# Four reorderings in a fused gated cross-attention and mixture-of-experts kernel: turns, residual, value weights and value tiles, and two early quarters of the shared expert

**Profiler page.** One profiled execution on the slowest core, in us unless ns is written; L12 is line 12 of the kernel. 1 busy time (PEld: TensorE's weight loads), 2 busy tenths in 40 slices (PEclk: granted clock), 3 DMA queues, 4 the chain that ended last, 5 costly groups with the idle time before them and its releaser, 6 DMA issues.

```text
span 485.4 us, 7714 instructions
## 1 busy us (share of the span) xinstructions
PE 474.2 (98%) x2765; PEld 283.8 (58%) x2765; DVE 303.9 (63%) x565; ACT 260.7 (54%) x418; POOL 193.8 (40%) x224
## 2 busy tenths in 40 slices
PE   8999999999999999999998999999999999999995
PEld 5655423333233323334555565689799799799994
DVE  2676779999999999997564589532333333323332
ACT  2677187777777777776645400305445346344440
POOL 2730177872221111111330024513556747757433
PEclk9999999999999999999999999999999999999999
DMA  7733508766763566211122001323434434544324
GB/s 247 238 101 103 149 6 231 219 174 184 212 159 87 159 170 173 66 36 51 38 86 88 1 1 44 100 75 78 60 49 65 78 53 68 76 67 67 45 31 45
DMA packets 36789, 48.30 MB, mean 100 GB/s; under 512 B 6288, under 2 KB 29968, under 8 KB 36752
## 3 DMA queue, kind: packets, MB, share of 16 engines
q1 hardware_dynamic: 22112, 26.43, 19.4%
q0 software_dynamic: 7344, 9.84, 13.4%
q10 hardware_dynamic: 7296, 11.54, 7.3%
HBM read 30.16 MB, written 14.29 MB: 92 GB/s over the span
## 4 chain that ended last, share of the span: by engine, by line
PE 94%; DVE 2%; DMA 2%; ACT 1%; issue 0%; POOL 0%; SPq 0%; POOLq 0%
PE ps L1317 73%; PE ps L1409 13%; PE ps L1701 2%; DMA wkv_sb<-in_w_kv 2%; PE ps L1712 2%; PE ps L1734 1%; PE ps L1539 1%; PE ps L1561 1%; PE ps L1333 1%; DVE neg_max L957 0%; DVE unit_region L1131 0%; PE ps L1401 0%; PE ps L1588 0%; ACT ctx_region L783 0%; POOL out L675 0%
## 5 line engine op out<-in xcount | busy, mean ns | idle before, releaser
L783 ACT ACTIVATE ctx_region<-ps 128x512 f32<-128x512 f32 x256 | 140.8, 594 | 51.9 <-PE ps L1317 51.8
L957 DVE TENSOR_REDUCE neg_max<-ps 128x2 f32<-128x1024 f32 x128 | 151.0, 1209 | 21.3 <-PE ps L1317 19.3
L1317 PE MATMUL ps<-unit_region 96*128 96x512 bf16 (+1 forms) x512 | 128.7, 380 | 1.0 <-ACT ctx_region L783 0.5
L1317 PEld LDWEIGHTS ps<-unit_region 96*128 96x128 bf16 (+1 forms) x512 | 45.0, 98 | 101.3 <-ACT ctx_region L783 45.6
L1317 PE MATMUL ps<-unit_region,ctx_region 128*128 128x128 f32 (+1 forms) x824 | 97.4, 274 | 0.0
L1317 PEld LDWEIGHTS ps<-unit_region,ctx_region 128*128 128x128 f32 (+1 forms) x824 | 94.3, 188 | 0.7 <-DVE x_sb L1105 0.3
L675 POOL DMA_INDIRECT out<-unit_region x39 | 61.3, 1572 | 53.8 <-DMA out<-unit_region 30.9
L1317 PE MATMUL ps<-dn_region,unit_region 128*128 (+1 forms) x294 | 70.0, 381 | 0.0
L871 ACT COPY ctx_region<-up_region 128x1536 f32 x33 | 48.5, 1472 | 35.1 <-PE ps L1317 27.5
L1274 DVE TENSOR_TENSOR unit_region<-unit_region,ps 128x384 f32<-128x384 f32 x35 | 19.4, 555 | 71.2 <-ACT unit_region L888 60.5
L1317 PEld LDWEIGHTS ps<-dn_region,unit_region 128*128 128x128 f32 x294 | 53.2, 190 | 8.4 <-issue 2.8
(11 more groups left out here) (206 smaller groups left out, 467.5 us busy)
## 6 DMA issues: line engine op xcount, KB each, us to landing
up_region<-in_w_upT ACTq DMA_DIRECT2D x9, 768.0 KB, 4.5
qk_parts<-up_region SPq DMA_DIRECT2D x24, 192.0 KB, 3.0
unit_region<-qk_parts SPq DMA_DIRECT2D x24, 192.0 KB, 4.0
dn_region<-in_w_downT ACTq DMA_DIRECT2D x9, 384.0 KB, 5.4
unit_region<-up_region SPq DMA_DIRECT2D x48, 64.0 KB, 2.6
unit_region<-qk_parts SPq DMA_DIRECT2D x24, 128.0 KB, 4.1
x_rows<-rows SPq DMA_DIRECT2D x4, 512.0 KB, 2.9
out<-x_sb SPq DMA_DIRECT2D x4, 512.0 KB
```

Source lines behind the costliest of these rows:

```text
L783: nc.scalar.activation(probs[:, k % 8, :], bank(SCORE_HOME[u, k]), ACT.Exp).then_inc(exp_done, 1)
L957: nc.vector.tensor_reduce(neg_max[:, s, 2 * p:2 * p + 2], bank(2 * (p % 2), 2), AX.X, ALU.max, negate=True).then_inc(max_done, 1)
L1317: return nc.tensor.matmul(o_, w, m, start=start, stop=stop)
```

**Starting point.**

| | before |
|---|---|
| device time, median of 3 | 486.96 us (486.75 to 487.53) |
| the profiled execution, its own time | 487.09 us |
| its span, first to last instruction | 485.4 us |
| mean granted TensorE clock | 0.999 |
| PE (TensorE matmul) busy | 474.2 us, 98% |
| DVE (VectorE) busy | 303.9 us, 63% |
| ACT (ScalarE) busy | 260.7 us, 54% |
| POOL (GpSimd) busy | 193.8 us, 40% |
| PE's share of the chain that ended last | 94% |

**Reference program.**

```python
x = x + tanh(g_xattn[0]) * xattn(layernorm(x), ctx)      # x, ctx: (4, 512, 256) f32
x = x + tanh(g_ffn[0]) * ffn(layernorm(x))

def xattn(x, mem):                  # 16 heads of 16
    k, v = split(mem @ W_kv); q = x @ W_q
    return softmax(q @ k.T * 16 ** -0.5) @ v @ W_proj + b_proj

def ffn(x):                         # 8 experts, the best 2 of each row, hidden size 384
    top_logits, top_idx = top_k(x @ gate_w.T, 2)
    comb = scatter(softmax(top_logits), top_idx)
    out = sum(comb[:, e] * (silu(x @ wg[e].T) * (x @ wu[e].T)) @ w_down[e].T for e in range(8))
    return silu(x @ sg_gate.T) * (x @ sg_up.T) @ sg_down.T + out     # the shared expert, and the chosen ones
```

**Modification.** Five pieces move; no instruction of arithmetic is added or taken away.

- Head, loads: the value weights are issued ahead of tile 0 of `x` on the same queue, tile 0 gets a semaphore of its own, and VectorE takes its statistics last.
- Head, values: the value tiles and query parts of entry 3 stand one place earlier between the pairs of unit 1, so that a projection stands between the turned maxima and the first pair.
- Unit 15: VectorE adds residual 6 before it takes out unit 14's result, not after.
- Unit 15: the shared expert's first quarter stands after score visit 12, ahead of the third value product, and the second quarter ahead of the fourth, where the first one stood.
- After attention: `turn_rows(2)` stands after the shared product `(0, 1)`, `turn_rows(3)` within `(0, 2)`, and the router after it; ScalarE copies the turned rows of entry 2 after two of the shared SiLUs, not before.

```diff
+FIRST_SHARED_AT = 12
@@ SyncE's queue
-            sp.dma_start(x_sb[:, 0:1, :], x_dram[:, 0:1, :]).then_inc(x_in[0], 16)
             sp.dma_start(wkv_sb[:, :, D:2 * D], ...).then_inc(wv_in, 16)
+            sp.dma_start(x_sb[:, 0:1, :], x_dram[:, 0:1, :]).then_inc(first_x_in, 16)
@@ ScalarE
             copy_rowsT(1)
             rstd_of(3)
-            copy_rowsT(2)
...
             shared_silu(0, 0)
             shared_silu(0, 1)
+            copy_rowsT(2)
             copy_rowsT(3)
@@ VectorE
-            dve.wait_ge(x_in[0], 16 * 2)
-            ln_stats(0, 1)
+            dve.wait_ge(x_in[0], 16)
+            ln_stats(0, 1, tiles=(1, 2, 3, 0), ahead_of_last=lambda: dve.wait_ge(first_x_in, 16))
...
             for i, u in enumerate((UNITS - 2, UNITS - 1)):
+                if i:
+                    residual(len(PROJECT_AT[0]))
                 take_out(u - 1)
...
-                for n in range(len(PROJECT_AT[i])):
+                for n in range(i, len(PROJECT_AT[i])):
@@ TensorE, head
             turn_max(0, 0)
-            for p in range(TB):
-                if p:
-                    project_v(3, (p,))
-                first_pair(1, p)
+            project_v(3, (1,))
+            first_pair(1, 0)
+            project_v(3, (2,))
+            first_pair(1, 1)
+            project_v(3, (3,))
+            first_pair(1, 2)
+            first_pair(1, 3)
+            project_q(3, 0, (0,))
             first_pair(1, 4)
-            project_q(3, 0, (0,))
+            project_q(3, 0, (1,))
             first_pair(1, 5)
-            project_q(3, 0, (1,))
             project_q(3, 1, (0,))
             first_pair(1, 6)
@@ TensorE, unit 15 and after
+                if (i, k) == (1, FIRST_SHARED_AT):
+                    pe.wait_ge(first_rowsT, 1)
+                    pe.wait_ge(w_ffn_in, 16 * 2 * (E + 1))
+                    first_shared(0, 0)
...
             pe.wait_ge(attn_done, B * DC - 1)
-            pe.wait_ge(first_rowsT, 1)
             project_half(NT - 2, 0)
-            pe.wait_ge(w_ffn_in, 16 * 2 * (E + 1))
-            first_shared(0, 0)
+            first_shared(0, 1)
             pv(UNITS - 1, (UNITS - 1) % NG, TB - 1)
             pe.wait_ge(x1_done, NT - TB)
             for t in (NT - TB, NT - TB + 1, NT - 1):
                 project_half(t, 0)
-            first_shared(0, 1)
...
             turn_rows(1)
-            turn_rows(2)
             pe.wait_ge(x1_done, NT)
             shared_up(0, 1, True)
-            turn_rows(3)
-            ...
-            shared_up(0, 2, True, between=route_all)
+            turn_rows(2)
+            shared_up(0, 2, True, between=lambda: turn_rows(3))
+            for b in range(B):
+                router(b)
             turn_logits()
```

More of the change, by code:

```diff
@@ L325, in build @@
         ctx_in = [sem(f"ctx_in{b}") for b in range(B)]
+        first_x_in = sem("first_x_in")
         first_ctx_in = [sem(f"first_ctx_in{c}") for c in range(DC)]
@@ L904, in _, with ln_stats @@
             nc.vector.memset(eps_sb[:, :], EPS)
-            def ln_stats(b, n):
-                for t in range(b * TB, (b + 1) * TB):
+            def ln_stats(b, n, tiles=None, ahead_of_last=lambda: None):
+                tiles = tiles or range(b * TB, (b + 1) * TB)
+                for t in tiles:
+                    if t == tiles[-1]:
+                        ahead_of_last()
                     last = nc.vector.bn_stats(stats[:, t, :], x_sb[:, t, :])
@@ L1628, in _ @@
             turn_rows(1)
-            turn_rows(2)
             pe.wait_ge(x1_done, NT)
             shared_up(0, 1, True)
-            turn_rows(3)
-            def route_all():
-                for b in range(B):
-                    router(b)
-            shared_up(0, 2, True, between=route_all)
+            turn_rows(2)
+            shared_up(0, 2, True, between=lambda: turn_rows(3))
+            for b in range(B):
+                router(b)
             turn_logits()
```

**Estimate beforehand.** The prediction took TensorE to bound the kernel, busy 474.2 of 485.4 us. Filled idle time of 0.5 + 0.6 + 0.45 + 0.1 + 0.55 = 2.2 us gave 484.8 us, range 483.8 to 486.1 us.

**Effect.** The kernel needs nearly the same time, 0.36% less.

| | before | after |
|---|---|---|
| device time, median of 8 runs each | 486.98 us (486.66 to 487.53) | 485.24 us (485.02 to 485.85) |
| ratio | | 0.9964, 95% interval 0.9954 to 0.9974 |
| the profiled execution, its own time | 487.09 us | 485.16 us |
| its span | 485.4 us | 483.3 us |
| PE busy | 474.2 us | 473.7 us |

The kernel became 1.74 us faster. The work is the same, and so is the clock: what went is in the main idle time of TensorE, 11.2 us before and 483.3 - 473.7 = 9.6 us after. The spans of the two profiled executions differ by 0.5 us more; that stands in the busy time, whose ends are modelled, 0.44 us of it ahead of the keys of entry 1 (12.85 and 12.41 us busy).

A forecast was written before the change was run, and what follows sets the result against it.

The forecast's parts named there:

- idle time of TensorE which is filled passes to the end: TensorE's idle time at the five places passes to the end if nothing behind it waits for anything but TensorE.
- the value weights, issued a transfer earlier, give 0.5 us: Head: value projection waited 0.77 us for its weights; 0.5 us comes back, tile 0's later arrival being covered by 1.1 us.
- the value tiles among the pairs of unit 1 give 0.6 us: Unit 1's pairs: they leave TensorE idle 0.54 us; 0.6 us back, since modelled ends hide some waiting.
- VectorE's adding residual 6 first gives back all 0.45 us: Unit 15, projection 8: the 0.45 us wait for residual 6, whose projection had long been done, goes entirely.
- the two quarters of the shared expert, put earlier, give 0.1 us: Unit 15: they fill 0.26 us ahead of the third value product but uncover VectorE's last turning; 0.1 us counted.
- the turns and the router give 0.55 us: After attention: a shared product fills entry 2's 1.25 us wait, the router's result copy stays bare, some 0.7 us; 0.55 net.
- The way to the other side: After attention: ScalarE's late copy delays third turn, router and routing; TensorE waits for experts, 488.2 us; slower by over 0.2%: 0.03.

**Why the prediction was right.**

The forecast was 484.8 us, the time 485.24 us, a gain of 1.74 us where 2.2 us were forecast. The main cause of the measured outcome: TensorE sets the pace, and 1.65 us of its idle time are filled at three places, 0.54 us behind the turned maxima of unit 0, where a value projection now covers ScalarE's copy, 0.34 us in unit 15 and just behind it, and 0.77 us between the turn of entry 1's rows and the logits' turn, where a shared product now covers ScalarE's copy of these rows. To see this in a time, both kernels were also run with every second scatter-add sent to a second table, which is left out of the output. Their runs lie at two levels, and the change took the lower level from 486.83 to 485.19 us, 1.64 us. Next to nothing behind waited for anything else: the lead at the end of the head stood unchanged 162 us later, and of 1.90 us at the logits' turn 1.84 us were there at the table's products and at the last scatter-add. (These leads include 0.25 us that was there at the turned maxima; it comes from the spread of the first loads between traces.)

Step by step:

- That idle time of TensorE which is filled passes to the end. Right. The Trainium skill, Perfetto Trace Analysis, section Optimization Strategies (under Optimizing DMA Performance), says to keep the matmul engine as busy as can be and to speed up what blocks it; the trace agrees, with 98% PE busy in the span and 1.65 us of filled idle time that is 1.64 us in the time.
- That the value weights, issued a transfer earlier, give 0.5 us. This step failed: it was 0 us. The value products did start earlier (9.24 us instead of 10.09 us, medians of five traces with the new order of loads and five with the old), but the keys of entry 1 did not (14.50 us, median of the four with all statistics, and 14.52 us), nor did the turned maxima (49.13 and 49.08 us). The step counted one dependency, the first turn on the rows, with 1.1 us to spare, and took it as fixed. In fact the rows themselves moved: VectorE's statistics started 0.35 us later (medians 9.41 and 9.06 us), as tiles 1 to 3 of x landed later. And a second dependency stood close behind: the keys of entry 1 wait for VectorE's residual, which follows the rows on that engine and in the kernel before ended at 12.76 + 1.28 = 14.04 us, 14.85 - 14.04 = 0.8 us ahead of them. With the whole change, but three of the four statistics left out, the keys of entry 1 started 0.7 us earlier than with all four, the maxima stood at 48.30 us and the time was 484.24 us: once the weights come earlier, VectorE's chain from x sets the head.
- That the value tiles among the pairs of unit 1 give 0.6 us. It measured 0.54 to 0.55 us in every kernel that had them (11.24 us instead of 11.79 us from the turned maxima to unit 0's third score). All of it came from the one gap behind the turned maxima, not from the stretch of pairs.
- That VectorE's adding residual 6 first gives back all 0.45 us of the wait at projection 8. By itself, put into the kernel before, it gave 0.41 us (33.79 us instead of 34.20 us from the first projection to the turn of entry 1's rows). Inside, it was 0.62 us at projection 8, of which 0.16 us went back in a wait for GpSimd's rows of entry 0, which take 4.84 us and don't move, and 0.05 us behind it.
- That the two quarters of the shared expert, put earlier, give 0.1 us. The mechanism was named, but the sign was wrong: in the whole change with the quarters back in their old places the same interval was 33.79 us, with them early 33.87 us. So they cost 0.07 to 0.08 us in the trace, and the times (485.18 and 485.33 us) show no gain either. They save 0.32 us up to the third value product, but the last output's turning on VectorE is now bare, which costs 0.39 us.
- That the turns and the router give 0.55 us, net of a bare copy of 0.7 us. The copy was sized rightly (0.71 us), the net gain too small: 0.77 us (12.25 us instead of 13.02 us from the turn of entry 1's rows to the logits' turn), alone in the kernel before as well as in the whole change. The 1.25 us that the trace of before gives as the wait at the turn of entry 2 counts from the modelled end of the last matmul. By starts, this turn came 259.58 - 257.29 = 2.29 us after that of entry 1, where the next instruction otherwise follows after 257.04 - 256.16 = 0.88 us: 1.41 us. By starts again, the logits' turn now comes 268.41 - 265.75 = 2.66 us after the router, where before the next instruction came after 268.49 - 266.60 = 1.89 us: 0.77 us. That is 0.64 us of the net gain. Another 0.11 us lies in a shared product of four matmuls, which took 270.31 - 268.49 = 1.82 us up to the logits' turn before and takes 263.06 - 261.35 = 1.71 us up to the turn of entry 3 now; why is open.
- The way to the other side, a late copy by ScalarE that holds the turns, the router and the routing up. It didn't come: within the shared product that now stands ahead of the turn of entry 2 (3.60 us from 257.04 us) ScalarE loaded its table, and its two SiLUs ended at 261.27 us, 0.28 us before the copy of entry 2's rows could start. None of the turns of entries 2 and 3 shows a wait.

So 0.5 + 0.6 + 0.45 + 0.1 + 0.55 = 2.2 us was in fact 0 + 0.54 + 0.41 - 0.07 + 0.77 = 1.65 us. Two terms gave nothing, and the last one's 0.22 us more hid a part of it. That the time fell into the forecast range says nothing for the term of the loads: the range was wide enough to lose its 0.5 us, and here the errors partly cancelled by luck.

**What to carry to other kernels.**

Where one engine is busy 98% of the span, a reordering is worth the idle time that it fills, place by place; sum those, and look at each place for the second thing that the engine will wait for once the first is gone, with its distance. A transfer that is put ahead can make another one land later, here one on another queue by some 0.4 us: look at what lands later and whose chain starts there. Read a gain of half a microsecond at the start as an interval between two instructions inside each trace, not as the difference of two traces' clocks, for the same instruction stood anywhere from 48.94 to 49.41 us in five kernels that are alike up to it.

**What the runs showed of the hardware.**

A single VectorE instruction showed two durations, and the times of single runs show two levels. In the kernel before, the marks are compared on VectorE while GpSimd starts its products:

```profile
288.33 0.55 DVE L1201 TENSOR_SCALAR unit_region<-ctx_region,place 128x1248 bf16<-128x1248 bf16 x1
288.38 8.20 POOL L648 TENSOR_TENSOR unit_region<-ctx_region,unit_region 128x1248 bf16<-128x1248 bf16 x3 [32.76 <-DVE ctx_region L1196]
```

The kernel before with its scatter-adds spread over two tables differs from it up to here only by the stores from 229 us on that set the second table to zero. In its profiled execution, whose own time was 488.28 us, the same two instructions, and behind them TensorE:

```profile
288.09 2.66 DVE L1195 TENSOR_SCALAR unit_region<-ctx_region,place 128x1248 bf16<-128x1248 bf16 x1
288.14 7.52 POOL L652 TENSOR_TENSOR unit_region<-ctx_region,unit_region 128x1248 bf16<-128x1248 bf16 x3 [32.76 <-DVE ctx_region L1190]
```

```profile
291.39 10.57 PE L1311 MATMUL ps<-xnT,up_region 128*128 128x512 f32 x24 [1.24 <-DVE unit_region L1092]
```

VectorE's instruction takes 2.66 us instead of 0.55 us, GpSimd's three take 7.52 us instead of 8.20 us, and TensorE waits 1.24 us for VectorE's next result. Both follow the same VectorE instruction, and they start 0.05 us apart. The Trainium skill, SBUF — State Buffer, section Who interferes with whom, says that the two engines share a pair of ports, that a `tensor_scalar` in a two-port mode and a GpSimd instruction exclude each other for a whole instruction, and that the first to issue blocks the other. The durations in the two traces agree with the exclusion: 2.1 us more on one side, 0.7 us less on the other. The order doesn't come out of them: VectorE's recorded start is 0.05 us ahead in both, and in one of them it is VectorE that is held up.

In that one execution the loss is in the trace: from the turn of entry 1's rows to the table's products TensorE takes 301.80 - 257.05 = 44.75 us, where the kernel before takes 300.53 - 257.29 = 43.24 us, 1.51 us less. That the same makes the two levels of the single runs, some 1.5 us apart, fits; but only one of ten profiled executions had the longer duration, and no kernel was run in which the two instructions can't meet, so it isn't shown.

On the chip of these runs with two tables the upper level came in 15 of 25 executions of the kernel before (three more lie between the levels), in 6 of 10 of that kernel with its adds in two tables, and, of the kernels with the change, in 2 of 10 of the whole change, in 4 of 10 without the early quarters and in none of 4 with fewer statistics. So it came less often with the change, and the medians of all runs differ by more than the 1.64 us; whether the change does that, and how, is open. None of the 8 runs each of the result, 486.66 to 487.53 us and 485.02 to 485.85 us, lies at the upper level.

The order of two loads on one queue moved the landing of a third on another. When the value weights were issued one transfer earlier, x's tiles 1 to 3, issued at 1.73 us as before, took 7.7 us to land instead of 7.3 us (medians of five traces each). The value weights themselves took 6.2 us instead of 7.9 us, and tile 0, issued one place later, 7.0 us instead of 5.3 us.
